# Attention scores from stacked bf16 parts, rewritten as paired matmuls on two fp32r parts

## The chip, the cores and the metric

One core of a Trainium2 chip runs the whole program. The metric is the device time of one execution in microseconds (us); runs of the same program on the same chip are compared.

## The reference, cut to what matters

```python
x = L0_attn_x                                   # [4, 1024, 256]
xn = _layernorm(x)
# causal attention, 16 heads of 16
q, k, v = (einsum('bld,dhe->blhe', xn, W) for W in (Wq, Wk, Wv))
a = einsum('bqhd,bkhd->bhqk', q, k) / 16 ** 0.5
a = softmax(where(tril, a, min))
s = einsum('blhe,hed->bld', einsum('bhqk,bkhd->bqhd', a, v), Wout)
# 8 experts, top 2, capacity 640; then silu
x = x + s * silu(experts(xn))
...                                             # a second layer: recurrence and feed-forward
```

Everything is float32. The change touches only how q and k are stored and how the scores `a` are made.

## The kernel before, in words

The program runs four blocks one after the other: `build_project` (layer norm, router, q, k, v), `build_attend` (attention), `build_experts`, `build_finish`. The change lies in the first two.

**build_project.** For each of 8 chunks of 512 tokens, TensorE makes four [128, 512] banks of q and k (`query_key`) and then v. ScalarE writes the first part of a bank, rounded to bf16, into `parts[.., 0, :]` (L444); VectorE subtracts it and leaves the remainder in `rest` (L589); ScalarE rounds that to the second bf16 part (`mid`, L436); GpSimd subtracts again for the third (L319). The three parts go to DRAM (`qk_parts`, L277), by the SP queue. Beside each bank VectorE makes one trial of a bisection for the router's capacity (L572 to L598), and TensorE counts it (L375). The integer operations L596 and L572 of this trial work on 8 elements a partition.

**build_attend.** The work is cut into 16 units: 4 batch rows times 4 groups (`QUADS`) of 4 heads. For a unit, `qst` and `kst` hold, on 96 partitions, the six products of parts that are kept (`TERMS`, six pairs times 16 dimensions), so that one bf16 matmul over 96 partitions gives a score. Two things are made of them:

- *Row tiles* (L872, here S): scores with the queries on partitions, only to find the maximum of each row. 48 of them a unit, 128 to 512 columns wide; VectorE reduces each (L979 with the causal mask on the tile that holds the diagonal, L983 without). They go round 3 banks (`NSCORE`).
- *Turned scores* (L910, here T): scores with the keys on partitions, with three more rows that hold the negated row maximum in three parts, against rows of ones. ScalarE takes the exponential of each (L954). They go round 3 banks too (`NTURNED`). GpSimd masks the diagonal tile, and TensorE multiplies by the values (L891, here PV), four heads side by side in column groups, two steps later (`LAG`).

Each unit has 12 steps. The turned scores of steps 0 to 11 are 512, 384, 256, 128, then 512 five times, then 384, 256, 128 columns wide. TensorE's order in a step is written by hand:

```python
for h in range(4):
    ...T of head h, after exp of three before is done...
    if tiles: row_tile(...)          # one S of the unit ahead, after its bank is free
    if s == TURN_MAX and h == 0: turn_max(u + 1)
    if h == 2: values(u, q, s - LAG) # PV of four heads
```

So a step has four T, four S, and one PV between the third and the fourth pair; there are 48 pairs a unit. The row tiles belong to the unit ahead. `HALVES` (L644) orders them within a head so that any four in a row mix wide and narrow ones.

When a unit's maxima are ready, VectorE splits them into three bf16 parts (`split_max`, 6 small operations), TensorE transposes them (L878), ScalarE copies them (L936) at step 9, and SP sends them to the three extra rows of `qst` (L771).

The first unit has no unit ahead of it: its 48 row tiles run alone. Ahead of them the loads of `qst` and `kst` (L754) have to land, and after them the maxima of unit 0, whose DMAs sit in the SP queue behind the loads of three more units.

## Time and profile before

| | |
|---|---|
| device time, median of 3 runs | 1388.84 us (1386.01 to 1389.62) |
| the profiled execution: its time, its span | 1391.79 us, 1389.8 us |
| build_project, from the start | to about 177 us |
| attention: first row tile, first turned score, last one | 193.7, 235.1, 677.2 us |
| row tiles in all, turned scores in all | 768, 768 |
| TensorE busy over the span | 89% |
| VectorE busy over the span | 72% |

The page gives each engine's busy time as a share of the span, and the timeline gives starts and durations of single instructions. A matmul's duration runs past the start of the next one, since they are pipelined: what one costs in a stream is the distance between two starts. What was read row by row stands further below.

### The profile page before, as it was taken

What the parts mean: (1) busy time and instruction counts of PE and PEld (TensorE: products, weight loads), DVE (VectorE), ACT (ScalarE), POOL (GpSimd) and SP (SyncE); (2) the same over time, 40 slices, a digit from 0 to 9 for tenths busy, and PEclk for the clock granted to TensorE, in tenths of its full rate; (3) what the DMA queues carried; (4) which work ended last, traced back from release to release, by engine and by line L of the source; (5) the groups of instructions that cost most, each with busy time, mean ns of one, the idle gap of its engine ahead of it and who ended that gap; (6) DMA issues with size and microseconds to landing.
All of it is one profiled execution on the core that took longest, in us unless ns stands there. A gap on an engine that the chain in (4) does not pass through costs nothing. (4 is left out here: it accounts for less than half of the span.)

```text
span 1389.8 us, 22947 instructions
## 1 busy us (share of the span) xinstructions
PE 1234.7 (89%) x8011; PEld 870.6 (63%) x8011; DVE 1006.8 (72%) x2544; ACT 698.2 (50%) x1462; POOL 359.7 (26%) x386
## 2 busy tenths in 40 slices
PE   6777636999999999999699999999986779999997
PEld 6666401333333333332299999999976768888887
DVE  7689977999999999985165556555662478888873
ACT  3355401777777778777544555354533333333332
POOL 1056461112211221387101000000041344444110
PEclk9999855999999999999799999999998799999999
DMA  8068899364565456512325324442232512222100
GB/s 298 2 146 173 174 144 178 41 90 64 78 88 86 64 81 89 95 48 61 92 97 204 121 78 159 167 174 91 101 125 68 152 31 61 69 69 69 39 16 31
DMA packets 110579, 139.55 MB, mean 100 GB/s; under 512 B 30772, under 2 KB 77558, under 8 KB 110464
## 3 DMA queue, kind: packets, MB, share of 16 engines
q1 hardware_dynamic: 103840, 123.65, 38.1%
q0 software_dynamic: 6144, 13.65, 3.9%
q10 hardware_dynamic: 480, 0.79, 0.4%
q8 instruction: 63, 1.03, 0.3%
q14 instruction: 52, 0.43, 0.1%
HBM read 92.68 MB, written 48.10 MB: 101 GB/s over the span
## 5 line engine op out<-in xcount | busy, mean ns | idle before, releaser
L954 ACT ACTIVATE probs<-scoreT 128x512 f32<-128x512 f32 (+3 forms) x768 | 326.1, 497 | 116.7 <-PE scoreT L910 110.7
L872 PE MATMUL score<-kst,qst 96*128 96x512 bf16 (+3 forms) x768 | 252.3, 345 | 28.5 <-DMA vst<-v_rows 22.3
L979 DVE CUSTOM_DVE_ANT_0 score<-score,queue 128x512 f32<-128x512 f32 (+3 forms) x512 | 246.2, 507 | 42.4 <-PE score L872 36.0
L910 PE MATMUL scoreT<-qst,kst 99*128 99x512 bf16 (+3 forms) x768 | 238.9, 333 | 12.2 <-issue 7.9
L910 PEld LDWEIGHTS scoreT<-qst,kst 99*128 99x128 bf16 x768 | 73.4, 98 | 196.7 <-ACT probs L954 138.5
L983 DVE TENSOR_REDUCE rowmax<-score 128x1 f32<-128x512 f32 x256 | 175.6, 686 | 8.5 <-PE score L872 8.5
L891 PE MATMUL outps<-probs,vst 128*17 128x512 f32 (+3 forms) x1536 | 162.3, 494 | 3.5 <-ACT outT L948 1.3
L838 POOL TENSOR_SCALAR_AFFINE_SELECT probs<-probs 128x512 f32<-128x512 f32 x128 | 81.6, 638 | 320.4 <-ACT probs L954 320.3
L1381 DVE TENSOR_TENSOR hlo<-hidden,hhi 128x320 fp32r<-128x320 f32 x128 | 81.7, 638 | 76.3 <-ACT hhi L1322 76.3
L872 PEld LDWEIGHTS score<-kst,qst 96*128 96x128 bf16 x768 | 75.9, 99 | 90.3 <-DMA vst<-v_rows 22.8
L1322 ACT CAST hhi<-hidden 128x320 fp32r<-128x320 f32 x128 | 58.9, 461 | 134.8 <-DVE hidden L1377 134.8
L1377 DVE TENSOR_TENSOR hidden<-act_out,ups 128x320 f32<-128x320 f32 x128 | 62.2, 486 | 56.6 <-ACT act_out L1318 34.6
L1220 POOL TENSOR_TENSOR state<-state,shares 128x1024 f32<-128x1024 f32 x8 | 19.2, 2399 | 292.3 <-DMA shares<-shares_t 292.3
L107 PE MATMUL yps<-split,fhhi 128*128 128x256 f32 x224 | 66.2, 295 | 21.1 <-DVE fhlo L1788 18.8
L1733 ACT CAST fhhi<-fhidden 128x512 fp32r<-128x512 f32 x48 | 29.8, 621 | 86.3 <-DVE fhidden L1865 86.3
L979 DVE DVE_READ_ACCUMULATOR2_ANT rowmax<- 128x1 f32 x512 | 72.6, 142 | 0.0
L1590 POOL DMA_INDIRECT answer<-answers,index x64 | 63.9, 999 | 23.5 <-issue 17.1
L818 POOL DMA_INDIRECT queues<-xn_all,slots x64 | 62.9, 983 | 15.7 <-issue 14.1
L891 PEld LDWEIGHTS outps<-probs,vst 128*17 128x17 f32 x1536 | 26.0, 96 | 63.4 <-ACT probs L954 48.7
L108 PE MATMUL yps<-split,fhlo 128*128 128x256 f32 x224 | 65.5, 293 | 0.0
L109 PE MATMUL yps<-split,fhhi 128*128 128x256 f32 x224 | 65.4, 292 | 0.0
L107 PEld LDWEIGHTS yps<-split,fhhi 128*128 128x128 f32 x224 | 45.1, 201 | 22.5 <-DVE fhlo L1788 19.5
(279 smaller groups left out, 3194.2 us busy)
## 6 DMA issues: line engine op xcount, KB each, us to landing
qk_parts<-parts SPq DMA_DIRECT2D x32, 384.0 KB, 2.9
qst<-qk_parts SPq DMA_DIRECT2D x96, 128.0 KB, 7.3
kst<-qk_parts SPq DMA_DIRECT2D x90, 128.0 KB, 7.9
fresh<-in_L_ffn_wg SPq DMA_DIRECT2D x8, 1024.0 KB, 7.3
fresh<-in_L_ffn_wu SPq DMA_DIRECT2D x8, 1024.0 KB, 9.4
raw<-in_L_ffn_wd SPq DMA_DIRECT2D x8, 1024.0 KB, 11.6
state<-attn_t SPq DMA_DIRECT2D x14, 512.0 KB, 3.9
queues<-zeros SPq DMA_DIRECT2D x10, 512.0 KB, 7.3
```

The costliest lines, as they stand in the source:

```text
L107: nc.tensor.matmul(out, left[0], right[0], start=first, stop=False)
L108: nc.tensor.matmul(out, left[1], right[0], start=False, stop=False)
L109: return nc.tensor.matmul(out, left[0], right[1], start=False, stop=last)
L838: nc.gpsimd.affine_select(out=tile, in_=tile, compare_op=ALU.is_ge, fill=0.0, base=0, pattern=[[0, 4], [1, P]], channel_multiplier=-1).the ...
L872: nc.tensor.matmul(bank[:, 0:width], qst[q][0:STACK, h, qt * P:(qt + 1) * P], kst[q][0:STACK, h, k0:k0 + width], start=True, stop=True).th ...
L891: mm = nc.tensor.matmul(outps[32 * h:32 * h + VW, off:BANK], vst[q][:, j, h * VW:(h + 1) * VW], probs[s % 3][:, h, off:BANK], start=j == 0 ...
L910: nc.tensor.matmul(scoreT[m % NTURNED][:, off:BANK], kst[q][:, h, j * P:(j + 1) * P], qst[q][:, h, qc * BANK + off:(qc + 1) * BANK], start ...
L954: nc.scalar.activation(probs[s % 3][:, h, off:BANK], scoreT[m % NTURNED][:, off:BANK], ACT.Exp).then_inc(exp_done, 1)
L979: nc.vector.tensor_tensor_reduce(out=bank, in0=bank, in1=causal[:, BANK - width:BANK], scale=1.0, scalar=-3e38, op0=ALU.add, op1=ALU.max, ...
L983: nc.vector.tensor_reduce(top, bank, AX.X, ALU.max).then_inc(max_done, 1)
L1381: nc.vector.tensor_tensor(hlo[:, f, cols], hidden[n % 2][:, :], hhi[:, f, cols].bitcast(F32), ALU.subtract).then_inc(hlo_done, 1)
L1590: nc.gpsimd.indirect_dma_start(answer[k][s][:, t, :], None, g.answers, bass.IndirectOffsetOnAxis(ap=index[s][:, k, t:t + 1], axis=0)).then ...
```

## The change

- q and k are kept in two fp32r parts instead of three bf16 ones; three products of parts are used instead of six. A score is then a matmul over 48 partitions (50 with the maxima). ScalarE's `mid` and GpSimd's second subtraction are gone; VectorE's subtraction writes the second part itself.
- `qst` and `kst` hold two heads each: one on partitions 0 to 49, one on 64 to 113. TensorE's order takes the heads 0, 2, 1, 3 for T and 1, 3, 0, 2 for S, so that a T and the S behind it lie in different halves of the partitions.
- A score matmul is never narrower than 256 columns (`NARROW`).
- The row tiles are ordered so that the four of a step are as wide as its turned scores, one of each head.
- The row maximum has two parts instead of three: `split_max` has 3 operations instead of 6, the transpose is in float32, and four DMAs a unit instead of three carry the maxima.
- A load of a term is two DMAs of half the rows in float32; there are 12 of 128 KB a unit, as before. `qk_parts` is written with 512 KB a bank instead of 384 KB.
- The rows of ones come by 16 small DMAs of ScalarE's queue instead of four memsets of VectorE and GpSimd.
- At the end of steps 0, 1, 4 and 5 (`FILLED`) TensorE makes one more matmul of the identity, whose result nothing reads.

```diff
-PARTS = 3
+PARTS = 2
-TERMS = [(0, 0), (0, 1), (1, 0), (1, 1), (0, 2), (2, 0)]
+TERMS = [(0, 0), (0, 1), (1, 0)]
...
-                    for m in range(MC):
-                        if 1 <= m <= KC and more:
-                            low_rows(n + 1, i + s, 1 - s, m - 1)
-                        pool.wait_ge(mid_done, PRIME + n * MC + m + 1)
-                        nc.gpsimd.tensor_tensor(parts[s][:, m, 2, :], rest[m % 2][:, :], parts[s][:, m, 1, :],
-                                                ALU.subtract).then_inc(lo_done, 1)
+                    if more:
+                        for c in range(KC):
+                            low_rows(n + 1, i + s, 1 - s, c)
...
-                        if m:
-                            mid(n, s, m - 1)
...
-HALVES = [(3, 0), (0, 0), (7, 0), (6, 1), (4, 0), (1, 0), (5, 0), (5, 1), (7, 1), (2, 0), (6, 0), (4, 1)]
-TILES = [(h, qt, half) for h in range(4) for qt, half in HALVES]
+HALVES = [(3, 0), (2, 0), (1, 0), (0, 0), (7, 1), (6, 1), (5, 1), (4, 1), (4, 0), (5, 0), (6, 0), (7, 0)]
+TURNED_HEADS = (0, 2, 1, 3)
+ROW_HEADS = (1, 3, 0, 2)
+TILES = [(h, qt, half) for qt, half in HALVES for h in ROW_HEADS]
+NARROW = 2 * P
+GROUP = 64
+PAIRS = 2
...
+FILLED = (0, 1, 4, 5)
...
+        def rows_of(h, count):
+
+            return slice(GROUP * (h % 2), GROUP * (h % 2) + count), h // 2
...
+            for a in range(2):
+                eng.dma_start(st[q][GROUP * a + n * DH:GROUP * a + (n + 1) * DH, :, :].bitcast(F32),
+                              g.qk_parts[side, part, 4 * DH * q:4 * DH * (q + 1), bass.ds(i * L, L)].rearrange(
+                                  "(h a d) t -> a d h t", a=2, d=DH)[a]).then_inc(stack_in[q], 16)
...
-                    nc.tensor.matmul(bank[:, 0:width], qst[q][0:STACK, h, qt * P:(qt + 1) * P],
-                                     kst[q][0:STACK, h, k0:k0 + width], start=True, stop=True).then_inc(score_done, 1)
+                    wide = max(width, NARROW)
+                    part, pair = rows_of(h, STACK)
+                    nc.tensor.matmul(bank[:, 0:wide], qst[q][part, pair, qt * P:(qt + 1) * P],
+                                     kst[q][part, pair, k0:k0 + wide], start=True, stop=True).then_inc(score_done, 1)
...
+                            low = min(off, BANK - NARROW)
+                            part, pair = rows_of(h, STACK + MAXROWS)
+                            nc.tensor.matmul(scoreT[m % NTURNED][:, low:BANK], kst[q][part, pair, j * P:(j + 1) * P],
+                                             qst[q][part, pair, qc * BANK + low:(qc + 1) * BANK],
                                              start=True, stop=True).then_inc(scoreT_done, 1)
...
+                    if s in FILLED and exists(i, unit):
+                        pe.wait_ge(max_copied, PRIME + u + 1)
+                        nc.tensor.matmul(small[:, :], g.ident[:, :], g.ident[:, :], start=True, stop=True)
...
+                for q in range(QUADS):
+                    for a in range(2):
+                        for r in range(MAXROWS):
+                            row = GROUP * a + STACK + r
+                            act.dma_start(kst[q][row:row + 1, :, :].rearrange("o h t -> o (h t)").bitcast(F32), ones).then_inc(ones_in, 16)
...
-                    if step == 3:
-                        nc.vector.tensor_copy(maxparts[:, 1, :, :], maxrest[:, :, :]).then_inc(max_step, 1)
-                    if step == 4:
-                        nc.vector.tensor_tensor(maxrest[:, :, :], maxrest[:, :, :], maxparts[:, 1, :, :],
-                                                ALU.subtract).then_inc(max_step, 1)
-                    if step == 5:
-                        nc.vector.tensor_copy(maxparts[:, 2, :, :], maxrest[:, :, :]).then_inc(max_step, 1)
```

## Rows read from the trace of the kernel before

**Rows 1.** The page, busy us of each engine (share, instructions).
```profile
PE 1234.7 (89%) x8011; PEld 870.6 (63%) x8011; DVE 1006.8 (72%) x2544; ACT 698.2 (50%) x1462; POOL 359.7 (26%) x386
```

**Rows 2.** Busy time by stretch: PE, PEld, DVE, ACT, POOL, clock, DMA share, GB/s.
```profile
94.00:140.00 46.00, 35.96 (x201) 29.32 (x201) 43.32 (x106) 24.04 (x39) 28.38 (x23) 1.00 0.86 184
...
262.00:560.00 298.00, 295.29 (x2091) 100.79 (x2088) 274.14 (x933) 228.72 (x552) 54.56 (x86) 1.00 0.58 81
```

**Rows 3.** Timeline of ScalarE: start, duration; the copy of the maxima, once a unit.
```profile
258.41 0.27 ACT L936 COPY maxturned<-small 96x128 bf16<-96x128 bf16 x1
...
561.43 0.27 ACT L936 COPY maxturned<-small 96x128 bf16<-96x128 bf16 x1
```

**Rows 4.** Timeline of VectorE, row tiles of the first unit, accumulator reads left out.
```profile
200.35 0.70 DVE L979 CUSTOM_DVE_ANT_0 score<-score,queue 128x512 f32<-128x512 f32 x1
...
200.96 0.33 DVE L979 CUSTOM_DVE_ANT_0 score<-score,queue 128x128 f32<-128x128 f32 x1
...
201.21 0.69 DVE L983 TENSOR_REDUCE rowmax<-score 128x1 f32<-128x512 f32 x1
201.81 0.56 DVE L979 CUSTOM_DVE_ANT_0 score<-score,queue 128x384 f32<-128x384 f32 x1
...
202.28 0.69 DVE L983 TENSOR_REDUCE rowmax<-score 128x1 f32<-128x512 f32 x1
202.89 0.42 DVE L979 CUSTOM_DVE_ANT_0 score<-score,queue 128x256 f32<-128x256 f32 x1
...
203.23 0.69 DVE L983 TENSOR_REDUCE rowmax<-score 128x1 f32<-128x512 f32 x1
```

**Rows 5.** Timeline of TensorE in a unit, end of one step and the next.
```profile
441.28 0.41 PE L891 MATMUL outps<-probs,vst 128*17 128x128 f32 x8
441.63 0.39 PE L910 MATMUL scoreT<-qst,kst 99*128 99x512 bf16 x1
...
443.00 0.38 PE L872 MATMUL score<-kst,qst 96*128 96x512 bf16 x1
443.31 1.05 PE L891 MATMUL outps<-probs,vst 128*17 128x512 f32 x8
444.30 0.39 PE L910 MATMUL scoreT<-qst,kst 99*128 99x512 bf16 x1
444.52 0.28 PE L872 MATMUL score<-kst,qst 96*128 96x256 bf16 x1
```

**Rows 6.** Timelines of VectorE and TensorE, two hand-overs of a score bank.
```profile
435.81 0.57 DVE L979 CUSTOM_DVE_ANT_0 score<-score,queue 128x384 f32<-128x384 f32 x1 [0.42 <-PE score L872]
...
436.49 0.39 PE L872 MATMUL score<-kst,qst 96*128 96x512 bf16 x1 [0.18 <-DVE rowmax L979]
...
444.84 0.43 DVE L979 CUSTOM_DVE_ANT_0 score<-score,queue 128x256 f32<-128x256 f32 x1 [0.51 <-PE score L872]
```

**Rows 7.** Timeline of TensorE in the experts' block, fp32r matmuls.
```profile
951.11 0.28 PE L108 MATMUL dps<-whi,hlo 128*128 128x256 f32 x1
951.23 0.28 PE L109 MATMUL dps<-wlo,hhi 128*128 128x256 f32 x1
```

**Rows 8.** Busy time by stretch, last unit, columns as in rows 2.
```profile
652.00:656.00 4.00, 3.33 (x25) 1.00 (x24) 0.00 (x0) 3.99 (x10) 3.52 (x5) 1.00 0.13 43
656.00:659.50 3.50, 3.06 (x16) 0.72 (x20) 0.00 (x0) 1.87 (x8) 3.14 (x5) 0.52 0.29 81
```

**Rows 9.** build_project: one line's min/median/max in ns, then two groups of instructions.
```profile
L596 DVE TENSOR_SCALAR bit<-bit x32: 160/452/1235, 66.9 to 163.8; 128x8 int32<-128x8 int32 x32
...
L319 POOL TENSOR_TENSOR parts<-rest,parts 128x512 bf16<-128x512 f32 x22 | 27.8, 1264 | 25.4 <-ACT parts L436 25.4
L596 DVE TENSOR_SCALAR bit<-bit 128x8 int32<-128x8 int32 x22 | 13.9, 632 | 0.0
```

**Rows 10.** The maxima's DMAs (L771) and the first turned score.
```profile
DMA to landing us min/median/max: 1.8/1.9/14.2
...
235.12 0.58 PE L910 MATMUL scoreT<-qst,kst 99*128 99x512 bf16 x1 [7.85 <-issue]
```

108 lines of the change are left out of this document (47 added, 61 removed).

## The prediction, made blind

> **What bounds the kernel now.** I read the page first for the shares, then stretches, then one attention unit instruction by instruction, since an average over the span hides the stages. On the page TensorE is busy 89% and VectorE 72% [rows 1]. By stretch this becomes two stages that matter here. In build_project (94 to 140 us) VectorE is busy 43.3 of 46 us and TensorE 36.0, with DMA at 0.86 of its engines: VectorE leads and DMA is close behind. In the middle of attention (262 to 560) TensorE shows 295 of 298 us and VectorE 274 [rows 2]; both look full, so the order of work decides. The rest of the program (experts, finish, from about 690 us) is untouched by the diff.
>
> The unit is very regular: the copy of the maxima comes at 258.41 and eleven units later at 561.43, 27.55 us a unit [rows 3]. What VectorE needs if it never waits is read where it runs alone: start to start 0.61 us for a masked tile of 512, 0.25 for 128, 0.60 for a plain 512, 0.47 for 384, 0.34 for 256 [rows 4]. A unit has 8 masked tiles of each width and 16 plain ones: 8 x 1.67 + 16 x 0.60 = 23.0 us, 4.5 below the period.
>
> Where the 4.5 go shows in TensorE's rows. A T of 512 takes 0.22 us to the next start, a PV of 512 takes 0.99 and one of 128 takes 0.35 (so about 0.56 and 0.78 for 256 and 384); and the PV starts 0.31 after the 512-wide S before it, 0.09 more than that S streams [rows 5]. Three limits compete in every step. PE: four T, four S, 0.09 and the PV. VectorE: four tiles. And a loop round the three banks, since the PV stands before the fourth pair: VectorE hands back a bank 0.20 after it is through (from 435.81, with 0.47 for the tile, to 436.49), and begins a 256-wide tile 0.32 after its matmul starts, 0.04 behind the matmul's duration [rows 5, 6]. The loop is 0.20 + (third S to PV) + PV + (T ahead of the fourth S) + (S to VectorE) + the tile. With the old order (1536 columns of S in each step, 0.66 us) the greatest of the three is, for steps 0 to 11: 2.19, 1.95, 2.45, 2.01, 2.19, 1.98, 2.62, 2.62, 2.62, 2.40, 2.18, 2.19, in sum 27.4. The measured 27.55 supports this reading: wide steps are TensorE's, and the others are VectorE's or the loop's.
>
> **The change, part by part.**
>
> Pairs. A T and its S lie in different halves of the rows. No row of before shows two row halves at work together; PV shows four column groups together (four heads of 512 in float32 in 0.99). The bounds of a 512-wide pair are 0.22 (full overlap) and 0.44 (none). fp32r matmuls with new weights each time start 0.12 apart at 256 columns [rows 7]; I take that as the distance of two starts when the streams overlap, so a pair costs 0.24 at any width, and S starts 0.12 behind T. This frees TensorE: 48 x 0.24 = 11.5 us instead of 15.8 us (18,432 columns each for T and S at 0.22 per 512).
>
> The loop and VectorE, however, stay. Steps now have tiles of one width. Step 0: VectorE 4 x 0.61 = 2.44. Step 1: 4 x 0.47 = 1.88. Step 2 (256 wide, PV of 512): 0.20 + 0.21 + 0.99 + 0.12 + 0.32 + 0.34 = 2.18. Step 3 (128 widened to 256, PV of 384): 1.88. Steps 4 and 5: 2.40 each. Steps 6 and 7: 0.20 + 0.31 + 0.99 + 0.12 + 0.43 + 0.60 = 2.65 each. Step 8: 2.66. Step 9: 2.41. Step 10: 2.18. Step 11: 1.88. The sum is 27.6, against 27.4 by the same reckoning before. TensorE's relief in the wide steps is met by the loop at the same 2.65, and the even spread of widths over the steps, 1.95 us of VectorE in each, is given up: steps 0, 4 and 5 become VectorE's at 2.4 where they were 2.0 to 2.2. So +0.2 us a unit; 14.7 units have row tiles beside them (units 0 to 13, and two thirds of 14): +3 us. Bounds: if S starts with T the seven loop-bound steps lose 0.12 each, -0.8 a unit, -12 us; if VectorE is never held the floor is 23.0, far off at -65 us, and excluded as long as a PV of 0.99 stands before the fourth pair.
>
> The Trainium skill (TensorE: Matmul & The Clock Gate, "Weight-path perf modes") states that the fast weight load is not used for FP32 weights, and that a plain load takes columns/1.2 ns, 107 ns for 128. By it a pair could not be below 0.21; the sum would be the same, as no step above hangs on the pair's 0.24.
>
> Filler. A 128-wide float32 matmul at four steps. Nearest rows: PV of 128, 0.35 with its changes of mode [rows 5]; below, 0.12. In steps 0, 1, 4, 5 TensorE needs 0.96 + 0.09 + PV 0.56 or 0.35 + 0.35 = 1.75 to 1.96, below VectorE's 1.88 to 2.44: hidden by VectorE, 0. If that cover were gone, 4 x 0.35 = 1.4 us a unit.
>
> The Trainium skill (TensorEngine Tiling (Array Packing), "Key Properties") says that changing the tiling mode drains TensorE, which speaks against pairs and filler. The trace has that drain already around each PV (0.09 ahead of it); by the rule the filler adds two a step, inside the same cover.
>
> split_max. Three operations of about 0.2 us less. They stand in steps 7 and 8, which were TensorE's and are now the loop's: 0. One more DMA for the maxima a unit: median landing 1.9 us [rows 10], with steps 10 and 11, 4 us, as cover: 0.
>
> build_project. ScalarE's `mid` and GpSimd's L319 (1.26 us each) go. VectorE's tiny L596 takes 160 ns at best but 632 on average while GpSimd subtracts [rows 9]: 0.47 x 32 = 15 us in all, on the engine that leads. 32 of GpSimd's 48 subtractions vanish, so up to -10 us. Against it, a bank writes 512 KB instead of 384; with v (544 KB a chunk) that is 2.6 MB instead of 2.1 a chunk, at a DMA share of 0.86 [rows 2]. By bytes DMA would need 1.08 of the time, +8 us in all; by packets (256 instead of 384 a bank, twice as long each) it is less. Between -10 and +8 I take -7, nearer the VectorE row since stores run a chunk behind.
>
> Start of attention. The first turned score waits until 235.12; the maxima's DMAs of unit 0 took 14.2 us against the median 1.9 [rows 10], since they queue behind three units' loads. Bytes and the number of those loads are the same, rows are 4 KB instead of 2. Between 0 and -12 I take -3. The 16 small DMAs of ones are issued by ScalarE while the first 48 row tiles run, 26 us in which it has nothing else; uncovered, some 8 us. The memsets of ones that go stood in a wait for loads: 0.
>
> Sum: 1391.8 (this execution's own time) + 3 - 7 - 3 = 1384.8. This execution stands 3.0 above the median of the runs, so 1382.
>
> **The rivals.** *No overlap.* The two halves run one after the other. Then a pair is 0.44, 0.34 or 0.24 and the steps 0, 1, 4, 5 become TensorE's with the filler (2.76, 2.15, 2.76, 2.55) and 6 to 8 too (2.84 each); sum 29.3, +1.9 a unit, +28: 1391.8 + 28 - 10 - 3 = 1407. It decides once a 512-wide pair costs over 0.38. For it: no row shows row halves together. Against: column groups do overlap.
>
> *The clock falls.* With less to do TensorE is granted half clock for stretches. In the last unit, where no S runs beside T, 652 to 656 was light (T of 512 and 384, PV of 256 and 128) and the clock fell to 0.52 for the next 3.5 us [rows 8]; build_project at 0.78 busy keeps full clock [rows 2]. After the change steps 0, 1, 4 and 5 resemble that stretch but for the filler. One such stretch a unit loses 1.7 us of work, of which some 0.5 is slack: +1.2 x 14.7 = +18: 1400. Two a unit: 1417.
>
> *The pair is better than taken.* S starts with T and banks filled in light steps carry over: -0.8 and about -0.7 a unit, -22 on top, 1357 (with the +3 replaced). For it: after a VectorE-led step all three banks are full. Against: my step reckoning misses before by only 0.15 with no carry-over.
>
> *Only build_project gains or loses.* DMA eats the VectorE gain and attention stays: 1389.
>
> **How the numbers follow.** Chances: forecast (1373 to 1386) 0.38; better pair (1350 to 1373) 0.17; nothing (1386 to 1393) 0.15; clock falls 0.17; no overlap 0.13. This kernel's measurement tells 0.3%, about 4 us. Faster than 1384.7: 0.33 of the forecast's 0.38, and 0.17, in all 0.50. Within: 0.05 and 0.13, 0.18. Slower: 0.32. The range leaves out the far tails of both sides: 1355 to 1406; the forecast's own is 1373 to 1386.
>
> **What would show it.** The copy of the maxima 27.3 to 27.8 us apart; S starting about 0.12 after T in wide steps; VectorE's gaps once a step, after the PV; L596 near 0.3 us; the granted clock 1.00 from the first unit to the last; first turned score near 225. I am wrong if the period is below 26.5 or above 28.5, or if fillers stand on the path.

## The result: 1.5% slower

| | before | after |
|---|---|---|
| device time, median (runs) | 1388.22 us (1386.01 to 1389.62, 4) | 1410.05 us (1401.69 to 1412.60, 4) |
| the profiled execution, its span | 1389.8 us | 1410.8 us |
| first row tile | 193.7 | 188.0 |
| first turned score | 235.1 | 223.1 |
| period of the maxima's copy | 27.55 | 29.00 |
| last turned score | 677.2 | 699.9 |

The ratio is 1.0148, 95% interval 1.011 to 1.0185. The difference is clear of zero, though smaller than 2%. 1382 us was forecast, with 1406 as the upper end. Where one run of a kernel stands over 1.5% above its fastest, at a lower granted clock, medians and ranges include it and ratios leave it out. The change did gain 12.0 us up to the first turned score. Then 476.8 us pass from the first turned score to the last instead of 442.0 (+34.8), and behind it 1.8 us come back; 34.8 - 12.0 - 1.8 = 21.0, the difference of the spans.

fp32r, the 4-byte type of the new parts, stands as f32 in the profile's rows of matmuls and weight loads.

Busy time of the changed kernel, from its page (answers to [rows 1]) and then by stretch: TensorE, its weight loads, VectorE, ScalarE, GpSimd, clock, DMA share, GB/s (answers to [rows 2]).

```profile
PE 1258.0 (89%) x8139; PEld 937.3 (66%) x8139; DVE 992.1 (70%) x2494; ACT 686.0 (49%) x1430; POOL 313.5 (22%) x351
```
```profile
94.00:140.00 46.00, 36.09 (x202) 29.50 (x201) 42.86 (x111) 16.49 (x24) 10.10 (x8) 1.00 0.92 229
262.00:560.00 298.00, 285.62 (x2072) 131.47 (x2071) 259.63 (x849) 220.03 (x525) 51.97 (x82) 1.00 0.51 78
```

In the middle of attention the clock is full, TensorE shows 12.4 us of gaps and VectorE 38.4: neither engine by itself explains a longer unit. The weight loads do stand out: 131 us for about as many loads (2071) as took 101 before (2088).

The copy of the maxima (answers to [rows 3]), ScalarE's timeline: start, duration. The first and the last row here stand eleven units apart, 318.98 us; the third is the last unit's.

```profile
248.48 0.26 ACT L939 CAST maxturned<-small 64x128 fp32r<-64x128 f32 x1
...
567.46 0.26 ACT L939 CAST maxturned<-small 64x128 fp32r<-64x128 f32 x1
...
655.88 0.26 ACT L939 CAST maxturned<-small 64x128 fp32r<-64x128 f32 x1
```

So the 34.8 us are made of 16.0 in eleven regular units (1.45 each), 2.1 in the first (up to the copy at 248.48), 3.0 in the next three, and 13.7 from the last copy to the last turned score (44.0 us, before 30.3).

**Where a wide step's time goes.** TensorE in two wide steps of the changed kernel (answers to [rows 5]): start, duration, and in brackets the wait ahead of it.

```profile
442.82 0.50 PE L870 MATMUL score<-kst,qst 48*128 48x512 f32 x1
443.25 1.05 PE L888 MATMUL outps<-probs,vst 128*17 128x512 f32 x8
444.23 0.49 PE L909 MATMUL scoreT<-qst,kst 50*128 50x512 f32 x1
444.24 0.72 PE L870 MATMUL score<-kst,qst 48*128 48x512 f32 x2
444.57 0.40 PE L909 MATMUL scoreT<-qst,kst 50*128 50x512 f32 x1
...
445.41 0.50 PE L909 MATMUL scoreT<-qst,kst 50*128 50x512 f32 x1 [0.21 <-ACT probs L957]
445.54 0.50 PE L870 MATMUL score<-kst,qst 48*128 48x512 f32 x1
445.97 1.05 PE L888 MATMUL outps<-probs,vst 128*17 128x512 f32 x8
446.96 0.49 PE L909 MATMUL scoreT<-qst,kst 50*128 50x512 f32 x1
...
448.14 0.49 PE L909 MATMUL scoreT<-qst,kst 50*128 50x512 f32 x1 [0.21 <-ACT probs L957]
...
448.69 0.62 PE L888 MATMUL outps<-probs,vst 128*17 128x512 f32 x4
```

The overlap is real: behind a PV, T and S start 0.01 us apart. But a matmul that starts behind a PV or behind a wait lasts 0.49 to 0.50 us, in the stream 0.39 to 0.40; and the PV comes 0.43 after its S (445.54, 445.97), where 0.31 was read before [rows 5]. The third T waits for an exponential each time. That is a loop over ScalarE which the forecast's three limits didn't have: T to PV 0.56, PV 0.99, the fourth T to its exponential 0.53 (446.96 to 447.49, next rows), the exponential about 0.49, its hand-over to the next third T the 0.16 that are left, in sum 2.73, the distance of the third T's (445.41 to 448.14). ScalarE's timeline of the same step:

```profile
444.76 2.06 ACT L957 ACTIVATE probs<-scoreT 128x512 f32<-128x512 f32 x4 [0.43 <-PE scoreT L909]
447.49 1.57 ACT L957 ACTIVATE probs<-scoreT 128x512 f32<-128x512 f32 x3 [0.66 <-PE scoreT L909]
```

The kernel before has the same loop. In its wide step from 445.99 to 448.59 it reads: third T to PV 0.53, PV 0.98, the fourth T to its exponential 0.43 (446.97 to 447.40), and 0.65 from there to the next third T (448.05), in sum 2.59. After the change 0.53 stands for the 0.43: that 0.10 is most of what this loop grew by (2.59 to 2.73). TensorE twice, ScalarE once, kernel before:

```profile
446.97 0.39 PE L910 MATMUL scoreT<-qst,kst 99*128 99x512 bf16 x1
448.05 0.39 PE L910 MATMUL scoreT<-qst,kst 99*128 99x512 bf16 x1
447.40 1.58 ACT L954 ACTIVATE probs<-scoreT 128x512 f32<-128x512 f32 x3 [0.61 <-PE scoreT L910]
```

**The weight loads**, grouped by shape over 262 to 560 us (busy us, mean ns), changed kernel and then the kernel before:

```profile
L870 PEld LDWEIGHTS score<-kst,qst 48*128 48x128 f32 x493 | 79.8, 184 | 8.4 <-DVE rowmax L989 3.4 <-DVE rowmax L993 2.3
L888 PEld LDWEIGHTS outps<-probs,vst 128*17 128x17 f32 x992 | 16.4, 95 | 24.3 <-issue 10.6 <-ACT probs L957 8.4
L922 PEld LDWEIGHTS small<-ident 128*128 128x128 f32 x84 | 12.5, 188 | 9.7 <-issue 9.7
```
```profile
L872 PEld LDWEIGHTS score<-kst,qst 96*128 96x128 bf16 x519 | 50.8, 98 | 31.4 <-DVE rowmax L983 4.7 <-DVE rowmax L979 3.4
```

128 columns of fp32r weights take 184 ns, of bf16 weights 98. Behind a PV the load doesn't start early: it starts within 0.01 us of its own matmul, in the kernel before (446.97) as in the changed one (matmul at 446.96):

```profile
446.97 0.10 PEld L910 LDWEIGHTS scoreT<-qst,kst 99*128 99x128 bf16 x1 [0.85 <-ACT probs L954]
```
```profile
446.95 0.18 PEld L909 LDWEIGHTS scoreT<-qst,kst 50*128 50x128 f32 x1 [0.85 <-ACT probs L957]
```

The difference of the loads, 0.09, is near the 0.10 that this matmul lasts longer (0.49 against 0.39). I read the one as the cause of the other; no run changes the load alone.

**The light steps.** VectorE, masked tiles of one width behind each other, three 512 and two 384 wide (answers to [rows 4]):

```profile
429.43 0.73 DVE L989 CUSTOM_DVE_ANT_0 score<-score,queue 128x512 f32<-128x512 f32 x1
430.08 0.73 DVE L989 CUSTOM_DVE_ANT_0 score<-score,queue 128x512 f32<-128x512 f32 x1
430.73 0.73 DVE L989 CUSTOM_DVE_ANT_0 score<-score,queue 128x512 f32<-128x512 f32 x1
431.38 0.60 DVE L989 CUSTOM_DVE_ANT_0 score<-score,queue 128x384 f32<-128x384 f32 x1
431.89 0.60 DVE L989 CUSTOM_DVE_ANT_0 score<-score,queue 128x384 f32<-128x384 f32 x1
```

No gap: VectorE leads here, as forecast, but a 512 takes 0.65 and a 384 takes 0.51 to 0.52, not the 0.61 and 0.47 of the mixed order in [rows 4]. The run before_sorted below shows 0.65 and 0.51 with bf16 too (starts at 442.36 and 443.01, 444.85 and 445.36), so this comes with the order.

**The last unit** by stretch (answers to [rows 8], columns as above):

```profile
656.00:666.00 10.00, 9.12 (x64) 3.88 (x56) 0.00 (x0) 7.22 (x22) 7.88 (x11) 1.00 0.12 39
666.00:721.00 55.00, 42.89 (x171) 17.91 (x171) 5.40 (x8) 24.20 (x53) 8.06 (x11) 0.50 0.27 88
```

Half clock for 55 us, where the kernel before had 3.4 us of it at 656 and 17 at 680.

**The start.** The maxima's DMAs, issue to landing (answers to [rows 10]), and one of the small operations of build_project's trial. The successor of L596 in [rows 9] is L579, 161 ns now. Part of the time has moved to its neighbour L581 (407 ns on average over its 32, where L598 took 191 before). The three operations L596, L572 and L598 took 37.0 us in all between 66 and 165 us, their successors take 30.5:

```profile
DMA to landing us min/median/max: 1.8/1.9/3.6
```
```profile
L581 DVE TENSOR_TENSOR limit<-limit,grow x32: 166/168/1273, 66.6 to 157.7; 128x8 int32<-128x8 int32 x32
```

### The profile page after: what moved, and what is told of

It is laid out like the page before. It is cut to its first block and busy times, and to the rows that moved or that the text cites. A ratio compares the mean times of both kernels' runs of the same rounds, so it can differ in the third digit from the quotient of the medians.

```text
span 1410.8 us, 23085 instructions
## 1 busy us (share of the span) xinstructions
PE 1258.0 (89%) x8139; PEld 937.3 (66%) x8139; DVE 992.1 (70%) x2494; ACT 686.0 (49%) x1430; POOL 313.5 (22%) x351
## 5 line engine op out<-in xcount | busy, mean ns | idle before, releaser
L957 ACT ACTIVATE probs<-scoreT 128x512 f32<-128x512 f32 (+3 forms) x768 | 330.3, 497 | 140.1 <-PE scoreT L909 132.3
L870 PE MATMUL score<-kst,qst 48*128 48x512 f32 (+2 forms) x768 | 274.5, 435 | 25.1 <-DMA vst<-v_rows 23.7
L989 DVE CUSTOM_DVE_ANT_0 score<-score,queue 128x256 f32<-128x256 f32 (+3 forms) x512 | 238.0, 519 | 67.5 <-PE score L870 67.3
L909 PE MATMUL scoreT<-qst,kst 50*128 50x512 f32 (+2 forms) x768 | 251.8, 416 | 20.8 <-ACT probs L957 20.6
L909 PEld LDWEIGHTS scoreT<-qst,kst 50*128 50x128 f32 x768 | 124.8, 192 | 201.4 <-ACT probs L957 174.2
L888 PE MATMUL outps<-probs,vst 128*17 128x512 f32 (+3 forms) x1536 | 169.7, 515 | 2.1 <-ACT outT L951 1.2
L870 PEld LDWEIGHTS score<-kst,qst 48*128 48x128 f32 x768 | 132.6, 195 | 50.9 <-DMA vst<-v_rows 24.2
L993 DVE TENSOR_REDUCE rowmax<-score 128x1 f32<-128x512 f32 x256 | 158.8, 683 | 9.4 <-PE score L870 7.9
L1734 ACT CAST fhhi<-fhidden 128x512 fp32r<-128x512 f32 x48 | 29.8, 621 | 86.7 <-DVE fhidden L1866 86.7
L1368 DVE TENSOR_TENSOR qlo<-tps,qhi 128x256 fp32r<-128x256 f32 x40 | 16.1, 416 | 61.0 <-ACT qhi L1311 61.0
```

The costliest lines, as they stand in the source:

```text
L870: nc.tensor.matmul(bank[:, 0:wide], qst[q][part, pair, qt * P:(qt + 1) * P], kst[q][part, pair, k0:k0 + wide], start=True, stop=True).then ...
L888: mm = nc.tensor.matmul(outps[32 * h:32 * h + VW, off:BANK], vst[q][:, j, h * VW:(h + 1) * VW], probs[s % 3][:, h, off:BANK], start=j == 0 ...
L909: nc.tensor.matmul(scoreT[m % NTURNED][:, low:BANK], kst[q][part, pair, j * P:(j + 1) * P], qst[q][part, pair, qc * BANK + low:(qc + 1) * ...
L957: nc.scalar.activation(probs[s % 3][:, h, off:BANK], scoreT[m % NTURNED][:, off:BANK], ACT.Exp).then_inc(exp_done, 1)
L989: nc.vector.tensor_tensor_reduce(out=bank, in0=bank, in1=causal[:, BANK - width:BANK], scale=1.0, scalar=-3e38, op0=ALU.add, op1=ALU.max, ...
L993: nc.vector.tensor_reduce(top, bank, AX.X, ALU.max).then_inc(max_done, 1)
```

## The experiments

Each is compared with runs of the kernel before on the same chip. "Unit" is the period of the maxima's copy where the granted clock is full.

### First set: filler, order, overlap, last unit

**no_fill**: the changed kernel without the filler.

```diff
-FILLED = (0, 1, 4, 5)
+FILLED = ()
```

> The changed kernel without its four filler matmuls a unit; nothing else. Theory A (VectorE's tiles of one width in the light steps, and dearer changes between row halves and column groups around each PV, make the unit 29.0 us long; the filler is hidden under VectorE): 28.8 to 29.0 us a unit, time within 5 us of the changed kernel as long as the clock holds. Theory B (the filler itself, 0.4 us plus its two changes of mode, stands on the path in steps 0, 1, 4 and 5): 27.4 to 27.8 us a unit, some 20 us less. Either way it shows whether the granted clock needs the filler in the middle units; if it falls there, the unit grows past 30.

1471.56 us (1468.02 to 1473.82), ratio 1.0572 (1.0551 to 1.0592). The clock falls and rises all through attention; the one unit at full clock takes 28.8 us. Against the 29.0 with filler, the filler's own price is about 0.2 us a unit, as far as one unit can tell, and it is what keeps the clock:

```profile
262.00:560.00 298.00, 288.45 (x1739) 123.99 (x1739) 228.29 (x748) 191.48 (x461) 45.69 (x72) 0.80 0.43 67
```

**mix_tiles**: other widths in each step, T and S still in opposite halves.

```diff
-TILES = [(h, qt, half) for qt, half in HALVES for h in ROW_HEADS]
+OLD = [(3, 0), (0, 0), (7, 0), (6, 1), (4, 0), (1, 0), (5, 0), (5, 1), (7, 1), (2, 0), (6, 0), (4, 1)]
+TILES = [(h, *OLD[(k + 3 * n) % 12]) for k in range(12) for n, h in enumerate(ROW_HEADS)]
```

> The changed kernel with the row tiles of a step of mixed width again (each head runs through the old order of widths, shifted by three from head to head), pairs still in opposite halves. Theory A: VectorE no longer leads steps 0, 1, 4 and 5 at 2.1 to 2.6 us and its tiles cost 0.60 and 0.48 instead of 0.64 and 0.52; 27.6 to 28.2 us a unit, 12 to 20 us less than the changed kernel. Rival (the order of widths doesn't matter; PV's changes of mode and the filler are all): 29.0 us a unit as before it.

1423.89 us (1417.47 to 1427.30), ratio 1.0226 (1.0196 to 1.0256), unit 29.4. Not the order, then, so far as this mix (1792 or 1408 columns of S in a step, before the widening to 256) can tell.

**same_half**: S in the same half of the rows as its T.

```diff
-ROW_HEADS = (1, 3, 0, 2)
+ROW_HEADS = (0, 2, 1, 3)
```

> The changed kernel with each S in the same half of the rows as the T ahead of it, so that the two can't run together. If the overlap of the pair is worth something here, T and S start 0.22 apart and the unit grows towards 29.8 to 30.5 us (15 to 22 us more in all). Rival (the overlap buys nothing, since ScalarE, VectorE and the loop round the banks lead): within 0.3 us a unit of 29.0.

Two of the four runs took 1433.89 and 1436.07 us, ratio 1.0311 (1.0288 to 1.0334). The other two took 1466.33 and 1499.81; the latter, which was profiled, has half clock from 159 to 402 us. The unit, at full clock behind that, is 30.7: the overlap of the halves is worth 1.7 us a unit. The ratio bears this out: 1.6% above the changed kernel's, some 23 us. The change does what it says; it has more to pay for than that.

**ghost_s**: in the last unit a second matmul in the other half beside each T, whose result nothing reads.

```diff
+                        if u == B * QUADS - 1 and exists(i, unit) and not tiles:
+                            pe.wait_ge(max_done, PRIME + B * QUADS * NTILE)
+                            part, pair = rows_of(ROW_HEADS[n], STACK)
+                            nc.tensor.matmul(score[n // 2][:, low:BANK], qst[q][part, pair, 0:P],
+                                             kst[q][part, pair, low:BANK], start=True, stop=True)
```

> The changed kernel with, in the last unit alone, where no S exists, a matmul of S's shape in the other half beside each T, whose result nothing reads. Theory: the half clock from 666 to 721 us came since T alone is too light; with the added matmuls the clock stays at 1.00 to the end of attention, the last unit is 13 us shorter and the time some 13 to 17 us less than the changed kernel's. Rival: the clock falls all the same (the activity of a 48-row matmul beside T doesn't count, or the fall comes from the wait for ScalarE), time unchanged within 5 us.

1404.37 us (1402.67 to 1406.55), ratio 1.0092 (1.0075 to 1.0109), 5.7 us less than the changed kernel's median (0.56% by the ratios), where 13 to 17 were expected. From the last copy of the maxima (661.64) to the last T (693.81) 32.2 us pass, not 44.0: nearly all of the last unit's loss was the clock.

```profile
660.00:698.00 38.00, 32.40 (x254) 13.02 (x254) 0.00 (x0) 26.06 (x65) 16.58 (x21) 1.00 0.16 45
```

In the run profiled the clock rose at 250.7 and not at 232.8, so its first unit took 6.6 us longer (31.9 from the first turned score to the copy at 254.28, not 25.3), which hides half of the gain in this profile. The other runs have no profile.

### Second set: type, height, the filler's form

**before_sorted**: the kernel before with the new order of row tiles.

```diff
-HALVES = [(3, 0), (0, 0), (7, 0), (6, 1), (4, 0), (1, 0), (5, 0), (5, 1), (7, 1), (2, 0), (6, 0), (4, 1)]
-TILES = [(h, qt, half) for h in range(4) for qt, half in HALVES]
+HALVES = [(3, 0), (2, 0), (1, 0), (0, 0), (7, 1), (6, 1), (5, 1), (4, 1), (4, 0), (5, 0), (6, 0), (7, 0)]
+TILES = [(h, qt, half) for qt, half in HALVES for h in range(4)]
```

> The kernel before with nothing changed but the order of its row tiles: four of one width in each step, one of each head, as in the changed kernel. If the order is what lengthened the unit, the copies of the maxima stand 28.5 us apart or more, and the time is 1403 or more. If it is not (the reckoning of the prediction gives +0.2 us a unit, for VectorE-led light steps), they stand 27.6 to 27.9 apart, and the time is 1389 to 1395.

1409.97 us (1406.41 to 1412.96), ratio 1.0151 (1.0118 to 1.0185), unit 29.13. My expectation missed: the order alone costs the bf16 kernel 1.6 us a unit. A wide step of it, TensorE:

```profile
455.90 1.05 PE L891 MATMUL outps<-probs,vst 128*17 128x512 f32 x8
456.88 0.39 PE L910 MATMUL scoreT<-qst,kst 99*128 99x512 bf16 x1
457.11 0.38 PE L872 MATMUL score<-kst,qst 96*128 96x512 bf16 x1
457.33 0.38 PE L910 MATMUL scoreT<-qst,kst 99*128 99x512 bf16 x1
...
458.73 0.62 PE L891 MATMUL outps<-probs,vst 128*17 128x512 f32 x4
```

Eight 512-wide matmuls at 0.22 and a PV fill 2.83 us without a gap (455.90 to 458.73), where the old order had two narrow S in the step and took 2.60 (445.99 to 448.59). I had put the changed kernel's wide step, with its pairs overlapped, into the expectation for a kernel that has none. It looked as if the order explained everything; mix2 below shows that it doesn't.

**bf16_half**: the kernel before with three of its six products (the other three are left out), so its score matmuls lie on 48 and 51 partitions.

```diff
-TERMS = [(0, 0), (0, 1), (1, 0), (1, 1), (0, 2), (2, 0)]
+TERMS = [(0, 0), (0, 1), (1, 0)]
...
```

The lines left out bring the rows of ones, which now start at partition 48, by small DMAs of ScalarE's queue, as in the changed kernel.

> The kernel before, with only the first three of its six products of bf16 parts (three are left out, and the scores with them): its score matmuls then lie on 48 and 51 partitions, no longer on 96 and 99, at the same widths, type and order. If a matmul on half of the rows makes each change to and from the values' column groups dearer, this kernel pays as well: the step from the 512-wide S to the PV is 0.43 instead of 0.31, the T behind a PV takes 0.49 instead of 0.39, the unit is 28.3 to 29.0, and the time 1400 to 1412. If the cost belongs to fp32r, all of it stays as before: 0.31, 0.39, a unit of 27.5, and 1388 or somewhat less, since half of the loads are gone.

1701.62 us (1699.70 to 1705.22), ratio 1.227 (1.223 to 1.231): half clock all through, 49.3 us a unit. Neither expectation can be read at that clock. TensorE shows no gap in this stretch and has half clock in all of it, where the kernel before, with the same order and widths on 96 and 99 partitions, has full clock [rows 2]. One thing can be read: with half of the loads gone, the first turned score comes 7.5 us after the copy of the first maxima, where the kernel before takes 15.4.

```profile
262.00:500.00 238.00, 238.00 (x935) 64.69 (x934) 136.38 (x417) 115.61 (x247) 24.14 (x38) 0.50 0.19 29
```

**full_height**: the changed kernel with each score matmul over both halves at once; the scores are sums of two heads.

```diff
-            return slice(GROUP * (h % 2), GROUP * (h % 2) + count), h // 2
+            return slice(0, GROUP + count), h // 2
```

> The changed kernel with every score matmul on 114 and on 112 partitions, both heads of a half at once (the scores are the sums of two heads; the rows between are zeroed first, which puts some 15 us ahead of attention). The type, the widths, the order and the filler are the same; a T and the S behind it then share rows and can't overlap. Compared with the version in which a pair shares one half (30.7 us a unit at full clock): if half of the rows makes the changes dearer, the S to PV step is back at 0.31, and the unit is 28.0 to 28.8. If the cost belongs to fp32r, it is 30.4 to 31.0 as there. In the first case the clock should also stay up better in the last unit, since twice the rows work.

1464.24 us (1458.97 to 1466.26), ratio 1.0544 (1.0505 to 1.0584), with attention starting 27 us later, for the zeroing and the rows of ones; unit 31.67, a microsecond more than same_half. Half rows as such are not dear: that theory falls. What stayed was the first matmul behind a PV, 0.50 us and 0.34 to the next, on full rows too. So the cost goes with the type, not with the rows; fp32r_old below tests that against bf16.

**fill_half**: the filler on half rows, in fp32r.

```diff
-                        nc.tensor.matmul(small[:, :], g.ident[:, :], g.ident[:, :], start=True, stop=True)
+                        part, pair = rows_of(3, STACK)
+                        nc.tensor.matmul(small[:, :], qst[q][part, pair, 0:P], kst[q][part, pair, 0:P], start=True, stop=True)
```

> The changed kernel with its filler made from the same half rows and type as the score matmuls (64-row fp32r, 128 wide) instead of the identity over 128 rows in float32. If the filler's own changes of mode are part of the longer unit, the unit shortens by up to 4 x 0.2 us. If they are hidden beside VectorE in the light steps, as the full-clock unit without any filler (28.8) has it, the unit stays at 28.8 to 29.0. And if the clock is held by the rows and passes of the filler's matmul, and not by TensorE having something to do, the clock falls again and again as it does without filler, and the time is 1440 or more; otherwise it is 1402 to 1412.

1464.12 us (1462.39 to 1468.80), ratio 1.0554 (1.0515 to 1.0592). A mean clock of 0.80 over 262 to 560, as without any filler; 28.8 us in a unit at full clock. This filler holds nothing.

### Third set: the old widths, the filler's place

**mix2**: the mix of widths of the kernel before in each step, one tile of each head (128 is still widened to 256).

```diff
-TILES = [(h, qt, half) for qt, half in HALVES for h in ROW_HEADS]
+OLD = [(3, 0), (0, 0), (7, 0), (6, 1), (4, 0), (1, 0), (5, 0), (5, 1), (7, 1), (2, 0), (6, 0), (4, 1)]
+TILES = [(h, *OLD[k // 4 * 4 + (k + n) % 4]) for k in range(12) for n, h in enumerate(ROW_HEADS)]
```

> The changed kernel with each step's four row tiles as wide as in the kernel before (512, 128, 512, 384 or 512, 256, 512, 256; 1536 columns in every step), one of each head, so that a T and its S still lie in opposite halves. The earlier mixed version had 1408 or 1792 columns in a step. Theory one: the unit got longer because light steps are VectorE's when all their tiles are wide (as the old kernel in the new order shows, 29.13 us a unit). Then the copies of the maxima stand 27.2 to 27.9 us apart and the time is 1388 to 1396, the start's 12 us gained and the last unit's 13 lost. Theory two: the changed kernel has a floor of its own near 29 us whatever the order (the filler and the pair between PV and filler, 0.85 us together, on TensorE's path in light steps; ScalarE's loop of 2.7 in wide ones). Then they stand 28.6 us apart or more, and the time is 1405 or more.

1415.44 us (1402.68 to 1424.62), ratio 1.0162 (1.0107 to 1.0217), unit 29.14 (eleven units 320.58):

```profile
254.71 0.26 ACT L940 CAST maxturned<-small 64x128 fp32r<-64x128 f32 x1
...
575.29 0.26 ACT L940 CAST maxturned<-small 64x128 fp32r<-64x128 f32 x1
```

Theory two: the fp32r kernel has a floor of its own near 29, in this order as in the sorted one. That before_sorted has the same period looks like a coincidence of two limits: its wide steps are TensorE's (2.83), those of the changed kernel and of mix2 mostly the loop's over ScalarE (2.72; 2.60 to 2.76 in mix2).

**fill_pv**: the filler ahead of the PV, no longer at the step's end. **mix2_fill_pv**: with mix2's order. **mix3_ghost**: also all plain 512-wide tiles in steps 6 to 9, and the last unit's second matmuls.

```diff
+                        if n == 2 and s in FILLED and exists(i, unit):
+                            pe.wait_ge(max_copied, PRIME + u + 1)
+                            nc.tensor.matmul(small[:, :], g.ident[:, :], g.ident[:, :], start=True, stop=True)
                         if n == 2 and s >= LAG and exists(i, unit):
                             values(u, q, s - LAG)
...
-                    if s in FILLED and exists(i, unit):
-                        pe.wait_ge(max_copied, PRIME + u + 1)
-                        nc.tensor.matmul(small[:, :], g.ident[:, :], g.ident[:, :], start=True, stop=True)
```

> The changed kernel with its filler ahead of the PV, behind the third pair, no longer at the end of the step: one change of mode each way less. Order as changed (four tiles of one width). If the filler is hidden beside VectorE in the steps 0, 1, 4 and 5, the unit stays at 28.9 to 29.1 us and the time at 1405 to 1413. If it is on TensorE's path, four steps lose some 0.3 us each: 27.8 us a unit and 1390 to 1396. The clock stays full in the middle either way.

> Both: the old widths of each step, and the filler ahead of the PV. Under theory one with VectorE spread evenly (1.95 us a step), TensorE's steps with filler (2.1 to 2.25 by the mixed version's rows) are the longer ones, so the filler's place is worth 0.2 to 0.3 in four steps only here: 26.4 to 27.2 us a unit, 1375 to 1387. Under theory two 27.8 to 28.5.

> A try at a better version: steps 6 to 9, which a loop over ScalarE holds at 2.4 to 2.7 us anyway, get all the plain 512-wide row tiles (VectorE 2.5 us), the other eight steps one tile of each width (1.75 us); the filler ahead of the PV; and in the last unit a second matmul in the other half beside each T, whose result nothing reads, against the low clock there. Theory one: 26.3 to 27.2 us a unit, half clock for less than 20 us at the end, 1368 to 1382. If the mix doesn't help, 28 us or more, 1395 or more.

1470.68 us (ratio 1.0598, 1.055 to 1.0647), 1527.19 us (1482.97 to 1550.46, mean granted clock 0.82 to 0.88, no ratio) and 1456.54 us (1.0463, 1.0421 to 1.0505). All three expectations missed. The same filler at another place no longer holds the clock (0.89 on the mean over 262 to 560 in fill_pv), and at full clock the units are 29.8, 30.3 and 30.3 us. The place fits that: there it stands between a pair and a PV, where VectorE waits for the next S. Why the clock is not held from there, no run shows.

### Fourth set: the type in the old order, and bf16 with two parts

**fp32r_old**: full_height with the old orders and without filler; scores are again sums of two heads.

```diff
-FILLED = (0, 1, 4, 5)
+FILLED = ()
-HALVES = [(3, 0), (2, 0), (1, 0), (0, 0), (7, 1), (6, 1), (5, 1), (4, 1), (4, 0), (5, 0), (6, 0), (7, 0)]
-TURNED_HEADS = (0, 2, 1, 3)
+HALVES = [(3, 0), (0, 0), (7, 0), (6, 1), (4, 0), (1, 0), (5, 0), (5, 1), (7, 1), (2, 0), (6, 0), (4, 1)]
+TURNED_HEADS = (0, 1, 2, 3)
...
-TILES = [(h, qt, half) for qt, half in HALVES for h in ROW_HEADS]
+TILES = [(h, qt, half) for h in range(4) for qt, half in HALVES]
```

> The changed kernel brought back to the old one in all but the type and two parts: old order of heads and row tiles, no filler, every score matmul on 112 or 114 partitions (the sums of two heads, the rows between zeroed first, some 15 us ahead of attention). Theory: a fp32r weight load takes 184 ns where bf16 takes 98, and shows whenever the one before can't cover it, once behind each PV at least. Then the unit is 27.55 + 12 x 0.09 to 0.11, and up to 0.4 more for the matmuls widened from 128 to 256: 28.6 to 29.1 us, with 0.33 from the first matmul behind a PV to the next. If the type costs nothing, it is 27.5 to 27.9. The clock: if full rows hold it, it stays full in the middle without any filler; if the filler is needed for fp32r as such, the unit is 30 us and more.

1444.72 us (1441.56 to 1447.89), ratio 1.0396 (1.0363 to 1.0429), unit 30.23, the clock full without a filler:

```profile
275.01 0.25 ACT L955 CAST maxturned<-small 64x128 fp32r<-64x128 f32 x1
...
607.59 0.25 ACT L955 CAST maxturned<-small 64x128 fp32r<-64x128 f32 x1
```

The type, with the least width of 256 that comes with it here, costs 2.7 us a unit, more than the 1.1 to 1.5 expected. A wide step, TensorE:

```profile
450.79 1.05 PE L903 MATMUL outps<-probs,vst 128*17 128x512 f32 x8
451.78 0.50 PE L924 MATMUL scoreT<-qst,kst 114*128 114x512 f32 x1
452.11 0.28 PE L885 MATMUL score<-kst,qst 112*128 112x256 f32 x1
452.23 0.40 PE L924 MATMUL scoreT<-qst,kst 114*128 114x512 f32 x1
452.47 0.40 PE L885 MATMUL score<-kst,qst 112*128 112x512 f32 x1
452.70 0.40 PE L924 MATMUL scoreT<-qst,kst 114*128 114x512 f32 x1
...
453.63 0.62 PE L903 MATMUL outps<-probs,vst 128*17 128x512 f32 x4
```

2.84 us where the kernel before takes 2.60 for the same step, and eleven of the twelve steps are 0.21 to 0.28 longer (from PV to PV, means of six units). Of this, 0.11 is the first matmul behind the PV (0.33 to the next instead of 0.22). Of the rest, two S were widened from 128 to 256 (0.12 to the next, 452.11, instead of 0.06), and a 512 in the stream takes 0.23 to 0.24 instead of 0.22. Over a unit, 16 of the 96 score matmuls are widened from 128; at 0.06 each that is up to 1.0 of the 2.7 by this estimate, which no run parts from the type.

**two_bf16**: the kernel before with only the first part of the change, in bf16. Three products are left out; the three kept are stacked twice with half of q.

```diff
-PARTS = 3
+PARTS = 2
-TERMS = [(0, 0), (0, 1), (1, 0), (1, 1), (0, 2), (2, 0)]
+TERMS = [(0, 0), (0, 1), (1, 0)] * 2
...
-                        nc.scalar.mul(parts[s][:, m, 0, :], qk[m % 2][:, :], DH ** -0.5 if m < KC else 1.0).then_inc(hi_done, 1)
-                        if m:
-                            mid(n, s, m - 1)
+                        nc.scalar.mul(parts[s][:, m, 0, :], qk[m % 2][:, :], DH ** -0.5 / 2 if m < KC else 1.0).then_inc(hi_done, 1)
```

> The kernel before with only the first part of the change, in bf16: two parts instead of three (no second rounding by ScalarE, no second subtraction by GpSimd, 256 KB a bank to DRAM instead of 384). The three products that are kept are stacked twice and q is halved, so that a score matmul still has 96 partitions; the product of the two second parts and those with the third are left out. Attention as before: 27.55 us a unit, the same clock. build_project should give at least what it gave in the changed kernel (5.7 us, first turned score 12 us earlier), and more as it stores half the bytes: 1370 to 1378. If the gain at the start was one of other things (the layout of the loads, the ones by DMA), 1380 to 1389.

1384.94 us (1381.95 to 1385.89), ratio 0.9959 (0.9943 to 0.9976), unit 27.55: two parts by themselves don't lengthen it. The first row tile stands at 188.03, as early as in the changed kernel. The DMA share in 94 to 140 is 0.64 at 138 GB/s, against 0.92 at 229 there, and the first row tile comes 5.7 us earlier in both: the bytes cost nothing that shows. The first turned score comes 4.6 us earlier, not 12; the other 7 us of the start therefore don't come of the two parts.

**two_bf16_ghost**: the same, with a second matmul beside each T of the last unit.

```diff
+                        if u == B * QUADS - 1 and exists(i, unit) and not tiles:
+                            pe.wait_ge(max_done, PRIME + B * QUADS * NTILE)
+                            nc.tensor.matmul(score[h // 2][:, off:BANK], qst[q][0:STACK, h, 0:P],
+                                             kst[q][0:STACK, h, off:BANK], start=True, stop=True)
```

> The same, and in the last unit a second matmul beside each T that reads 96 rows and whose result nothing uses. If the low clock in the last unit (half clock for 20 us in the kernel before) comes of TensorE's having no row tiles there, it goes away or shrinks: 3 to 8 us less than without. If it comes of the end of the unit, where TensorE waits for the last exponentials and the next block's weights, nothing changes: within 3 us.

1384.75 us (1381.20 to 1389.97), ratio 0.9973 (0.9953 to 0.9994): nothing, within 3 us as the second theory had it.

### Fifth set: the queue at the start

**before_early** and **two_bf16_early**: the first maxima go ahead of the loads of the third and fourth unit.

```diff
-                for q in range(QUADS):
+                for q in range(2):
                     load(0, q, keys=q > 0)
                 max_rows(0, 0)
+                for q in range(2, QUADS):
+                    load(0, q)
```

> The kernel before with one thing moved: on SP's queue the maxima of the first unit go ahead of the loads of the third and fourth unit. If their 14.2 us to landing is the queue of those loads, the first turned score comes 7 to 12 us earlier (223 to 228 us) and the time falls to 1377 to 1382, unless the later loads now hold up the row tiles of the third unit (about 20 us on). If the landing is slow for another reason (the small DMAs' own form), the first turned score stays near 235 and the time at 1386 to 1390.

> The bf16 version with two parts and the same move. The two gains stand one behind the other, so they add: first turned score at 219 to 223 us, 27.55 us a unit, 1371 to 1378, below both kernels. If the queue isn't the reason, it stays at 1382 to 1386.

The queue was the reason: in before_early landing takes 2.2 us at most, not 14.2, and from the copy of the first maxima to the first turned score 7.4 us pass in both, not 15.4 (before) and 16.5 (two_bf16). The first turned score comes at 225.1 (before 235.1, of which 2.0 lie ahead of the first row tile in this run) and at 221.6 (two_bf16 230.5). The maxima's DMAs in before_early:

```profile
DMA to landing us min/median/max: 1.7/1.9/2.2
```

But only part of the 9 to 10 us remains at the last turned score, 6.5 in the one (670.7, before 677.2) and 4.1 in the other. In before_early 2.4 us are given back in the next unit, where a T waits for the maxima's DMAs in its turn. In two_bf16_early this wait takes 2.78, and the clock is at half from 252.7 for 7.0 us; that unit is 5.9 longer. before_early:

```profile
256.49 0.39 PE L912 MATMUL scoreT<-qst,kst 99*128 99x512 bf16 x1 [2.24 <-DMA qst<-maxturned]
```

Both times lie above what was expected: 1385.41 us (1382.93 to 1390.69), ratio 0.9983 (0.9965 to 1.0), not told from no change; and 1382.37 us (1379.47 to 1385.03), ratio 0.9954 (0.9937 to 0.9970). The latter is the fastest version of this study, 0.5% below the kernel before and 2.0% below the changed one by the medians, and its interval overlaps that of two_bf16.

## Why the prediction was wrong

**The step that failed is the attention unit's term**: +0.2 us forecast, +1.45 measured, so +16 in the eleven regular units. The second, nearly as large, is the last unit, which was priced as before and took 13.7 longer. The ladder of full-clock units:

| step | unit | difference |
|---|---|---|
| before | 27.55 | |
| fp32r on full rows, widened to 256, old order, no filler (fp32r_old) | 30.23 | +2.7 |
| new order, filler (full_height) | 31.67 | +1.4 |
| half of the rows, one half for a pair (same_half) | 30.71 | -1.0 |
| opposite halves (after) | 29.00 | -1.7 |

The forecast's sum took the type as free: it read fp32r's 0.12 in a stream of 256-wide matmuls [rows 7], and said of the slow weight load that no step hangs on it. The stream is the case in which the load is covered. Each PV breaks the stream, and behind it the load starts only with its matmul.

Point by point:

- *Pairs overlap*: right, S starts 0.01 behind T after a PV. But the pair was priced at 0.24 at any width, and it was priced in a stream. A lone pair between PV and filler takes 0.42 to 0.43, and the S ahead of a PV takes 0.43 to it, not the 0.31 (0.21 for 256) that the loop's sum used. The rival "no overlap" is refuted, though its threshold (a 512-wide pair over 0.38) was crossed at just these places.
- *The three limits*: step 2 came out at 2.29 us (2.18 forecast), step 10 too; steps 0, 1 and 3 at 2.53, 2.01 and 2.07 (2.44, 1.88, 1.88); step 5 at 2.58 (2.40), with step 4 alone below its 2.40, at 2.36; steps 6 and 7 at 2.72 (2.65), and step 8 at 2.88 (2.66). These are distances from PV to PV. In sum the twelve steps are 29.0 where 27.6 was forecast, spread over eleven of them: 0.7 in the six that were VectorE's (0, 1, 3, 4, 5, 11), 0.7 in the others. In the light ones VectorE leads as forecast, at 0.04 to 0.05 more a tile than in the mixed order. In the wide ones a fourth limit ends last, the loop over ScalarE, 2.73. That the three limits had given 27.4 for the kernel before, with 27.55 measured, was partly luck: there too this loop ended a wide step, but at 2.59 it lay beside TensorE's 2.62.
- *Filler at nothing*: near for its time, about 0.2 us a unit. What it does was underrated: without it the kernel takes 1471.6 us. The rival "the clock falls" had its mechanism right, and in the middle it is kept off by this matmul at this place.
- *The clock in the last unit*: missed. The rival put its price on steps beside row tiles; it came where there are none, +13.7 us, and 11.9 of these went away with the ghost matmuls. The forecast had read in [rows 8] that this unit was at the edge already, and still priced it as before.
- *build_project -7*: the first row tile comes 5.7 us earlier, within a spread of about 2 us between executions (191.7 in before_early and 193.9 in before_sorted, whose build_project is that of the kernel before; 186.8 to 188.1 in the changed one and the versions that keep its build_project). The cost set against it (more bytes at a DMA share of 0.86) doesn't show, as two_bf16 has the same start with 0.64. What kept the gain from 10 is that part of the time moved to a neighbouring small operation: the three together give 6.5.
- *Start of attention -3*: 6.3 us, 12.0 in all. The reason given was the right one, the queue of loads, and two_bf16_early confirms it. From the copy of the first maxima to the first turned score 7.7 us pass in the changed kernel, before 15.4. That the longer rows of fp32r loads shorten this queue is only inferred: the maxima land after 3.6 us at most, and two_bf16, with the old form, has 15.0.
- *split_max, ones by DMA, one more DMA for the maxima*: each forecast at nothing. No run took them apart.

The Trainium skill (TensorE: Matmul & The Clock Gate, "LDWEIGHTS (loading the stationary operand)") gives a load as its columns divided by 1.2 ns: 107 ns for 128 columns, whatever the rows. The traces come near on bf16 (98) and agree on the rows (fp32r: 184 on 48, 190 on 112); they differ on fp32r, where the measured 184 decides. The forecast used the 107 for fp32r, and so had a sentence on the term that mattered, with too small a size, and set it aside because no step of its sum hung on it.

Open: how much of the 2.7 is the widening, why the step from fp32r_old to full_height costs 1.4 us (filler and order weren't parted on full rows), why full rows cost 1.0 more than half rows, and which part of the floor near 29 the ScalarE loop holds alone.

## What to carry to other kernels

- A price read in a back-to-back stream holds only there. Before changing a matmul's type, look up its weight load and count the places where the stream breaks (a matmul of another shape, a wait): each pays the uncovered load, here some 0.1 us, at least once in every step.
- Work out a step by every closed loop through it, the one over the activation engine too. When two engines are near each other, relief on one is worth only the distance to the next limit.
- A matmul that does nothing can be worth more than the optimization it accompanies, and it works by its form and place: check the granted clock in the profile first, in the lightest stretch above all.

## What the runs showed of the hardware

- bf16 matmuls on 48 and 51 partitions: granted clock 0.50 through the whole stretch 262 to 500 with TensorE busy without a break, where the same order on 96 and 99 partitions has 1.00. fp32r pairs on opposite half rows keep 1.00 over 262 to 560 with four float32 identity matmuls a unit at the step's end, fall to 0.80 with none or with a half-row fp32r filler, to 0.89 with the identity ahead of the PV; fp32r on 112 partitions keeps 1.00 with none.
- A weight load of 128 columns: bf16 97 to 98 ns, fp32r 184 to 190 ns, float32 identity 188 to 190 ns. Behind a PV it starts within 0.01 us of its matmul.
- Two fp32r matmuls on opposite row halves, 512 wide, start within 0.01 us of each other behind a PV; the next pairs follow at 0.34 and 0.23 us.
